# Queries from raw tokens and centred weights, keys once per head, value products and a weight spread moved

### What does this kernel compute?

```python
# x (4, 512, 128), ctx (4, 154, 128), mask (4, 512, 154); H = 16 heads, DK = 8, D = 128
def xattn0(query, key, value, mask, Wq, Wk, Wv, Wu, bu):
    scale = DK ** 0.25
    q = einsum('bsd,hdk->bhsk', query, Wq) / scale
    k = einsum('bsd,hdk->bhsk', key, Wk) / scale
    v = einsum('bsd,hdk->bhsk', value, Wv)
    scores = where(mask == 0, -1e9, einsum('bhsk,bhtk->bhst', q, k))
    out = einsum('bhst,bhtk->bhsk', softmax(scores), v)
    return heads_joined(out) @ Wu + bu

x = x + tanh(g_xattn[0]) * xattn0(layernorm(x), ctx, ctx, mask, ...)
x = x + tanh(g_ffn[0]) * moe_ffn(layernorm(x))        # top 2 of 8 experts, silu
x = x + tanh(g_xattn[1]) * xattn1(layernorm(x), ctx)  # K_hat = cos((y @ Wk + bk) @ Wr + br)
x = x + tanh(g_ffn[1]) * fp8_linear(layernorm(x))
```

### What was edited?

Keys are computed once per head (one product of 128 columns instead of four) and split into `k_hi` and `k_lo` in that compact form; a new product with 0/1 matrices (`copies`) copies the parts to their rows in PSUM, and both halves are then evacuated and laid into `kdiag` by four engines' steps. The tokens are transposed raw, the query weights are multiplied by the centring matrix, and the norm's scale is applied when ScalarE evacuates the compact queries; the f16 parts are then transposed by TensorE and copied to `qst`. The values' weights arrive by a transfer of their own on the other queue, behind the mask. `kc`, `z` and `cen` use another PSUM bank, and in the lists `kc` now stands behind the key blocks on ScalarE and waits for the second tile's queries, `cen` stands behind `max`. `v1` moves from behind `gate` to ahead of `proj`, and `w_up:0:3` from behind `khat` to ahead of `sc:1:2`. GpSimd clears `kdiag` and VectorE no longer does. The initial `warm` products go from 9 to 7, and short ones of 128 columns (`fill`) stand between the first steps.

```diff
@@ -286,28 +296,30 @@
...
             "tensor": listed("""
-                warm:7:9 kx xn0_t vx xn0_t:1 q q:0:1 q:1 row kc row:0:1 z cen max row:0:2 row:0:3 sc sc:0:1 row:1
+                warm:7:7 kx x_t fill:7:3 wq fill:7:7 k_cp fill:7:4 q q:1 vx fill:0:2 q_t fill:0:5 row q_t:1
+                row:0:1 kc z max cen row:0:2 row:0:3 sc sc:0:1 row:1
                 av max:0:1 row:1:1 row:1:2 sc:0:2 av:0:1 row:1:3 max:1 sc:0:3 sc:0:4 av:0:2 av:0:3 av:0:4 sc:1
-                sc:1:1 max:1:1 proj av:1 sc:1:2 sc:1:3 av:1:1 xn1_t sc:1:4 av:1:2 av:1:3 av:1:4 up up:0:1 wqk
-                proj:1 gate v1 up:0:2 down up:0:3 xn1_t:1 down:0:1 gate:1 up:1 down:0:2 down:0:3 up:1:1 up:1:2 x2_t
+                sc:1:1 max:1:1 v1 proj av:1 sc:1:2 sc:1:3 av:1:1 xn1_t sc:1:4 av:1:2 av:1:3 av:1:4 up up:0:1 wqk
+                proj:1 gate up:0:2 down up:0:3 xn1_t:1 down:0:1 gate:1 up:1 down:0:2 down:0:3 up:1:1 up:1:2 x2_t
                 down:1 s1 up:1:3 down:1:1 down:1:2 down:1:3 p1_t x2_t:1 o1 s1:1 warm:7:4 p1_t:1 warm:7:1 o1:1 xq
                 warm:7:8 xq:1 y1 warm:7:4 y1:1
                 """),
             "vector": listed("""
-                norm0 mask rq xn0 xn0:1 k_rows k_dve k_dve:0:1 q k_dve:0:2 vr q:0:1 row row:0:1 q:1 max row:0:2
+                norm0 k_lo mask rq k_back q_lo k_f k_f:0:1 k_f:0:2 k_f:0:3 q_lo:1 q_back row
+                row:0:1 k_b:0:0 max vr row:0:2
                 scales row:0:3 row:1 max:0:1 row:1:1 max:1 row:1:2 row:1:3 attn max:1:1 proj norm1 xn1 xn1_t w_fp8
                 attn:1 proj:1 norm1:1 gate xn1:1 pick xn1_t:1 down down:0:1 down:0:2 gate:1 down:0:3 pick:1 norm2
                 down:1 s1 down:1:1 down:1:2 down:1:3 norm2:1 p1_t o1 s1:1 norm3 sum:1 p1_r:1 xn3 p1_t:1 peak o1:1 norm3:1
                 xq_e xq_w xn3:1 xq peak:1 xq_e:1 xq_w:1 xq:1 yb x4 yb:1 x4:1
                 """),
             "scalar": listed("""
-                wk wq idents kx xn0_t xn0_t:1 vhi q k_act:0:3 q:0:1 q:1 kc gates z cen sc sc:0:1 w_up w_up:0:1
-                sc:0:2 sc:0:3 sc:0:4 w_up:0:2 sc:1 sc:1:1 sc:1:2 sc:1:3 xn1_t sc:1:4 khat w_up:0:3 up up:0:1 wqk
+                idents k_hi x_t wq k_front q_hi q_hi:1 q_front q_both:1 k_b:0:2 k_b:0:3 kc vhi gates z cen sc sc:0:1 w_up w_up:0:1
+                sc:0:2 sc:0:3 sc:0:4 w_up:0:2 sc:1 sc:1:1 w_up:0:3 sc:1:2 sc:1:3 xn1_t sc:1:4 khat up up:0:1 wqk
                 gate v1 up:0:2 xn1_t:1 up:0:3 up:1 gate:1 up:1:1 x2_t up:1:2 up:1:3 s1 p1_t x2_t:1 s1:1 p1_t:1 xu
                 xq xu:1 xq:1 ys ys:1
                 """),
             "gpsimd": listed("""
-                ident norm0 centre bias x_bu sums bias:1 bias_r zred w_lo w_lo:0:1 w_lo:0:2 norm1 w_gate w_fp8
+                ident centre zeros norm0 bias bias:1 k_b:0:1 sums x_bu bias_r zred w_lo w_lo:0:1 w_lo:0:2 norm1 w_gate w_fp8
                 w_lo:0:3 norm1:1 norm2 v1 norm2:1 norm3 xq norm3:1 xq:1
                 """),
...
@@ -322,6 +334,7 @@
         def _(sp):
             sp.dma_start(x_sb[:, :, :].rearrange("p s d -> p (s d)"), x[:, :]).then_inc(x_in, 16)
             sp.dma_start(mask_sb[:, :, :].rearrange("p s t -> p (s t)"), mask[:, :]).then_inc(mask_in, 16)
+            sp.dma_start(wv0[:, :], w_v[:, :]).then_inc(wv0_in, 16)
             sp.dma_start(ctxw_sb[:, :], w_ctx[:, :]).then_inc(ctxw_in, 16)
             sp.dma_start(rest_sb[:, :], w_rest[:, :]).then_inc(rest_in, 16)
...
+            def zeros(*_):
+                nc.gpsimd.memset(kdiag[:, :, :, :].rearrange("p g j t -> p (g j t)").bitcast(F32), 0.0
+                                 ).then_inc(kdiag_zero, 1)
+                nc.gpsimd.memset(v_col[:], 0.0)
+                nc.gpsimd.memset(bias_rest[:], 0.0)
+                nc.gpsimd.memset(one_col[:], 0.0).then_inc(pool_zeros, 1)
...
+            def key_blocks_back(_, j):
+                pool.wait_ge(bias_ready, ST)
+                pool.wait_ge(k_back_set, 1)
+                r = slice(ROWS * j, ROWS * j + ROWS)
+                nc.gpsimd.tensor_copy(kdiag[r, 2:NG, j, :], k_st[r, 2:NG, :]).then_inc(k_pool_rest, 1)
+                pool.wait_ge(k_pool_rest, 1)
...
-            def keys(*_):
+            def keys_high(*_):
+                act.wait_ge(k_mm, 1)
+                nc.scalar.activation(k_hi[:, :], ps[:, KB, 0:T], ACT.Copy, scale=QK_SCALE).then_inc(k_hi_set, 1)
+            def front_keys(*_):
                 act.wait_ge(ctx_in, 16)
-                act.wait_ge(k_mm, 1)
-                nc.scalar.activation(k_hi[:, :, :], quarters(ROWB), ACT.Identity, bias=cst("one")
-                                     ).then_inc(k_hi_set, 1)
...
+                if j == 2:
+                    act.wait_ge(k_back_set, 1)
                 r = slice(ROWS * j, ROWS * j + ROWS)
...
-            def key_weights(*_):
-                act.wait_ge(ctx_in, 16)
-                act.wait_ge(pool_zeros, 2)
-                spread(wk_x, wk0).then_inc(wkx_set, 1)
-
-            def query_weights0(*_):
-                act.wait_ge(first_in, 16)
-                act.wait_ge(pool_zeros, 2)
-                spread(wq_x, w_a("wq0")).then_inc(wqx_set, 1)
+                nc.scalar.activation(kdiag[r, 2:NG, j, :], k_st[r, 2:NG, :], ACT.Copy).then_inc(k_rest, 1)
...
+            def copy_x(*_):
+                act.wait_ge(x_tr, 1)
+                nc.scalar.activation(x_t[:, :, :].rearrange("p s q -> p (s q)"), ps[:, XB, 0:ST * P], ACT.Copy
+                                     ).then_inc(x_t_set, 1)
+            def centred_query_weights(*_):
+                act.wait_ge(wq0_mm, 1)
+                nc.scalar.activation(wq0_c[:, :], ps[:, WQB, 0:P], ACT.Copy, scale=QK_SCALE).then_inc(wq0_set, 1)
+            def queries_high(s, _):
+                act.wait_ge(q_mm[s], 1)
+                act.wait_ge(kept_set, 1)
+                act.wait_ge(parts_zero, 1)
+                dst = q_parts[:, s, :, :].rearrange("p g c -> p (g c)")
+                nc.scalar.activation(in_parts(dst, Q_HIGH),
+                                     q_place(s).rearrange("p (b k) -> p b k", k=DK).unsqueeze(2).broadcast_to(
+                                         [P, H, 2, DK]), ACT.Copy, scale=rstd_q[:, s:s + 1]).then_inc(q_hi_set[s], 1)
+            def front_queries(s, _):
+                act.wait_ge(q_turned[s], 1)
+                nc.scalar.activation(qst[:, s, 0:2, :].rearrange("p g q -> p (g q)"),
+                                     bank(QFRONTB[s]).bitcast(F16)[:, 0:2 * P], ACT.Copy).then_inc(q_front[s], 1)
+            def all_queries(s, _):
+                front_queries(s, _)
+                act.wait_ge(q_turned[s], 2)
+                nc.scalar.activation(qst[:, s, 2:NG, :].rearrange("p g q -> p (g q)"),
+                                     bank(QBACKB[s]).bitcast(F16)[:, 0:2 * P], ACT.Copy).then_inc(q_back[s], 1)
...
-            def key_rows(*_):
+            def keys_low(*_):
                 dve.wait_ge(k_hi_set, 1)
-                nc.vector.scalar_tensor_tensor(out=k_st[:, :, :], in0=k_hi[:, :, :], scalar=cst("k_part"),
-                                               in1=quarters(ROWB), op0=ALU.mult, op1=ALU.add).then_inc(k_st_set, 1)
+                nc.vector.scalar_tensor_tensor(out=k_lo[:, :], in0=ps[:, KB, 0:T], scalar=QK_SCALE, in1=k_hi[:, :],
+                                               op0=ALU.mult, op1=ALU.subtract).then_inc(k_lo_set, 1)
+            def back_keys(*_):
+                dve.wait_ge(k_copied, 1)
+                nc.vector.tensor_scalar(k_st[:, 2:NG, :], ps[:, ROWB + 2:ROWB + NG, 0:T], cst("one"), None, ALU.add
+                                        ).then_inc(k_back_set, 1)
...
+            def key_blocks_front(_, j):
+                if j == 0:
+                    dve.wait_ge(k_front_set, 1)
+                    dve.wait_ge(kdiag_zero, 1)
                 r = slice(ROWS * j, ROWS * j + ROWS)
-                nc.vector.tensor_copy(kdiag[r, :, j, :], k_st[r, :, :]).then_inc(k_ready, 1)
+                nc.vector.tensor_copy(kdiag[r, 0:2, j, :], k_st[r, 0:2, :]).then_inc(k_ready, 1)
...
+                nc.vector.tensor_copy(kdiag[r, 2:NG, j, :], k_st[r, 2:NG, :]).then_inc(k_rest, 1)
...
             def query_scale(*_):
                 dve.wait_ge(rstd_ready[0], 1)
                 dve.wait_ge(peak_ready, 1)
-                settled(nc.vector.scalar_tensor_tensor(out=rstd_q[:, :], in0=any_kept[:, :], scalar=0.0,
-                                                       in1=rstd[:, 0, :], op0=ALU.is_gt, op1=ALU.mult))
...
-            def query_norm(s, _):
-                scale(0, s, x_sb[:, s, :], xn[:, 0, s, :], rstd_q[:, s:s + 1])
+                nc.vector.scalar_tensor_tensor(out=rstd_q[:, :], in0=any_kept[:, :], scalar=0.0, in1=rstd[:, 0, :],
...
-            def query_parts(s, k):
-
-                dve.wait_ge(q_hi_set[s], k + 1)
-                nc.vector.scalar_tensor_tensor(out=q_rows(qst, s, k), in0=q_rows(q_hi, s, k), scalar=cst("q_part"),
-                                               in1=q_place(s, k), op0=ALU.mult, op1=ALU.add
```

(150 more changed lines are left out.)

113 lines of the change are left out of this document (49 added, 64 removed).

### What does the profiler show before the change?

The page is one execution under the profiler, slowest core; times in us unless marked ns, Lnnn a source line. Parts: engine busy times, 40 slices in busy tenths (PEclk is TensorE's granted clock), DMA queues, the critical chain, the costliest instruction groups (busy, mean ns, idle before and its releaser), DMA issues.

```text
span 55.1 us, 1467 instructions; the slowest of 8 cores (53.8 to 55.1 us)
## 1 busy us (share of the span) xinstructions
PE 46.9 (85%) x544; PEld 34.5 (63%) x544; DVE 37.4 (68%) x120; ACT 30.2 (55%) x70; POOL 24.6 (45%) x54
## 2 busy tenths in 40 slices
PE   4999089797999999799999999999999795997500
PEld 2338049565767677466789999999998572533000
DVE  2851749989898175962694775769868859776840
ACT  0850397944099649817699975305569323234310
POOL 5967450009988899707350920000291042282200
PEclk9999999999999999999999999999999999999999
DMA  0595999997000000000000000000000000000011
GB/s 0 129 259 113 249 278 333 351 345 263 5 12 0 0 0 0 12 0 0 0 0 12 6 6 0 0 0 12 0 6 0 0 0 0 0 0 0 0 48 48
DMA packets 1591, 3.42 MB, mean 62 GB/s; under 512 B 176, under 2 KB 1200, under 8 KB 1328
## 3 DMA queue, kind: packets, MB, share of 16 engines
q1 hardware_dynamic: 1296, 3.05, 19.4%
q10 hardware_dynamic: 288, 0.28, 1.6%
HBM read 3.20 MB, written 0.13 MB: 61 GB/s over the span
## 4 chain that ended last, share of the span: by engine, by line
PE 57%; DVE 17%; DMA 9%; ACT 5%; issue 5%; POOL 1%; ACTq 1%; DVEq 0%
PE ps L1087 12%; DMA first_sb<-w_first 9%; PE ps L1023 9%; PE ps L954 4%; PE ps L957 4%; PE ps L1069 4%; PE ps L991 3%; PE ps L1070 3%; PE ps L1071 3%; DVE acc L782 3%; PE ps L996 2%; DVE inv_sum L732 2%; DVE kdiag L679 2%; DVE k_st L664 2%; DVE x L819 1%
## 5 line engine op out<-in xcount | busy, mean ns | idle before, releaser
L364 POOL TENSOR_TENSOR rstd<-mv,half_neg 128x1 f32<-128x1 f32 (+1 forms) x7 | 4.1, 582 | 14.4 <-DVE mv L645 14.3
L1143 PE MATMUL ps<-const-float32-0.0 128*128 128x512 bf16 x26 | 8.2, 458 | 0.8 <-PEq L1218 0.8
L1087 PE MATMUL ps<-w_sb,h_sb 128*128 128x128 f32 x64 | 8.4, 279 | 0.0
L547 ACT ACTIVATE probs<-ps 128x512 f32<-128x512 f32 x10 | 5.6, 596 | 5.0 <-PE ps L996 4.6
L1087 PEld LDWEIGHTS ps<-w_sb,h_sb 128*128 128x128 f32 x64 | 7.6, 192 | 0.2 <-issue 0.2
L710 DVE TENSOR_REDUCE neg_max<-ps 128x4 f16<-128x616 f32 x8 | 6.3, 803 | 0.8 <-PE ps L957 0.7
L782 DVE SCALAR_TENSOR_TENSOR acc<-ps,wx,acc 128x128 f32<-128x128 f32 x14 | 4.9, 351 | 1.6 <-PE ps L1087 1.1
L572 ACT ACTIVATE h_sb<-ps 128x512 f32<-128x512 f32 x8 | 4.6, 589 | 2.2 <-PE ps L1071 2.1
L1069 PE MATMUL ps<-xn_hi,w_hi 128*128 128x128 f16 x32 | 5.7, 219 | 0.0
L1071 PE MATMUL ps<-xn_hi,w_lo 128*128 128x128 f16 x32 | 5.7, 219 | 0.0
L1070 PE MATMUL ps<-xn_lo,w_hi 128*128 128x128 f16 x32 | 5.7, 219 | 0.0
(11 more groups left out here) (191 smaller groups left out, 109.1 us busy)
## 6 DMA issues: line engine op xcount, KB each, us to landing
w_sb<-w SPq DMA_DIRECT2D x2, 1024.0 KB, 9.9
rest_sb<-w_rest SPq DMA_DIRECT2D x1, 263.5 KB, 6.2
ctxw_sb<-w_ctx SPq DMA_DIRECT2D x1, 193.0 KB, 5.9
mask_sb<-mask SPq DMA_DIRECT2D x1, 154.0 KB, 4.6
ctx_wk_sb<-ctx_wk ACTq DMA_DIRECT2D x1, 148.5 KB, 3.0
x_sb<-x SPq DMA_DIRECT2D x1, 128.0 KB, 2.8
first_sb<-w_first ACTq DMA_DIRECT2D x1, 128.0 KB, 5.2
out<-x SPq DMA_DIRECT2D x2, 64.0 KB, 1.5
```

The costliest lines, as they stand in the source:

```text
L547: nc.scalar.activation(probs[:, s, u, :], bank(SCB + n % 2), ACT.Exp).then_inc(probs_ready, 1)
L1087: last = nc.tensor.matmul(down_place(s, e), h_sb[:, s, 2 * e + c, :], w2_sb[:, 2 * e + c, :], start=(c == 0), stop=(c == 1))
L1143: nc.tensor.matmul(bank(idle), zero.broadcast_to([P, P]), zero.broadcast_to([P, 4 * P]), start=True, stop=True)
```

### What were the times without the change?

| | |
|---|---|
| time, median of 3 runs (lowest to highest) | 56.89 us (56.51 to 57.07) |
| the profiled execution: its own time | 56.89 us |
| its span, slowest of 8 cores (53.8 to 55.1) | 55.1 us |
| busy PE / PE weight loads | 46.9 us (85%) / 34.5 us (63%) |
| busy DVE, ACT, POOL | 37.4 us (68%), 30.2 us (55%), 24.6 us (45%) |
| chain that ended last, by engine | PE 57%, DVE 17%, DMA 9%, ACT 5%, issue 5% |
| first row scores (L954) begin | 10.65 us |
| first exponential (L547) begins | 15.04 us |

### Did it help?

The kernel now needs 3.4% more time.

The changed kernel takes 58.83 us (median of 4 runs, 58.41 to 59.91), the kernel before 56.70 us on the same chip (4 runs, 56.49 to 57.07). The ratio is 1.034 with a 95% interval from 1.030 to 1.039: slower by some 2 us. The ratios of this document leave out every run in which one of the two dies (cores 0 to 3, 4 to 7) lagged the other at a lower granted clock, or which took over 1.5% more than the fastest run of its kernel, here the one of 59.91 us; the medians are those of all runs.

The account below looks back on a forecast made before the run. The prediction took a chain through small steps to bound the kernel up to about 13.5 us, then mostly TensorE. Its terms, 0.4 + 0.4 + 0.1 = 0.9 us, led from 56.89 to 56.0 us, range 55.1 to 57.0 us.

Parts of the forecast that it names:

- First row scores at 8.8 us, 1.8 us sooner: Kernel start: halved weights' transfer and shorter float32 products let first row scores begin about 8.8 us, some 1.8 us sooner.
- z_k at 12.3 us, the third group 0.4 us sooner: Ahead of the third row-score group: z_k comes at about 12.3 us on ScalarE, moving that group only 0.4 us sooner.
- v1, the values' product of the second attention, gives 0.4 us and the moved spread of expert weights 0.1 us: Later part: v1 fills TensorE's wait ahead of proj, 0.4 us; the moved weight spread starts the first silu sooner, 0.1 us.
- The strongest way to slower: Kernel start: ScalarE's longer list delays z_k by a microsecond, or the clock falls; time 57.6 us, chance of slower 0.13.

### Why was the prediction wrong?

The forecast was 56.0 us, faster; measured were 58.83 us, slower. The main cause is the order of steps around z and cen, two products of the second attention: TensorE's list puts the third group of row scores behind cen, cen waits for z_k (the evacuation of z), and z_k stands on ScalarE behind two query evacuations and two key blocks. The time from the first row scores to the first exponential grew from 4.39 to 6.01 us on every core with the full clock, and from the first row scores to the end from 42.12 to 43.33 us. With z behind the third group, cen behind the first scores and nothing else changed, that stretch is 42.73 us, no core's clock fell, and the kernel took 56.71 us (median of ten runs; 0.996 of the kernel before by the six runs that had no late core).

- *First row scores at 8.8 us, 1.8 us sooner.* This step failed. They begin at 9.72 us on average instead of 9.90 us, so 0.18 us sooner, and on the latest core at 10.86 instead of 10.65 us, so later. 8.8 us is what the best cores reach (8.60 and 8.96), while the 10.65 us it was set against is the latest core of the kernel before. The shorter products did save: the query product begins 0.55 us sooner on average. But from it to the row scores it is now 2.67 us instead of 2.30, through the evacuation, the transposes, a second evacuation and four key copies.
- *z_k at 12.3 us, the third group 0.4 us sooner.* This step failed with it. The chain from the first row scores to z_k was sized rightly, 3.5 us (12.3 - 8.8), measured 3.49. It had to be compared with the 2.06 us that the same stretch took before; the sum compared two clock times of unlike cores. So 1.4 us lost in the stretch, with 0.18 us gained ahead of it, became a gain of 0.4: z_k moved from 11.96 to 13.21 us on average, 1.25 us later.
- *v1, the values' product of the second attention, gives 0.4 us and the moved spread of expert weights 0.1 us.* Right in size. In the kernel before, these moves alone shortened the part behind the first exponential by 0.53 us (37.73 to 37.20) and the time to 0.988 of it. In the changed kernel that part is 0.41 us shorter, but this is not theirs alone, as it is 37.76 us, not shorter at all, once z and cen are moved back.
- *The strongest way to slower: ScalarE's list delays z_k by a microsecond, or the clock falls; 57.6 us.* Both happened, z_k by 1.25 us on average, and the price was too low because the time is that of the slowest core. Two effects on single cores come on top. First, TensorE thins out while it waits for kz (which z is computed from) and z_k, to 0.73 and 0.94 us busy of 2 on the two traced cores that lost their clock, and the granted clock then fell to half (1.2 GHz). By the mean clock this happened on 5 of 32 cores; on the two traced ones it cost 1.66 us by the end, against cores that kept it. With those waits filled by idle products, or shortened by moving z and cen, no mean clock of 112 cores was under 0.979, and with the waits filled the time fell from 58.83 to 58.36 us. Second, only seven idle products stand ahead of the keys instead of nine. They end at 3.9 us, where TensorE then waits up to 0.9 us for the context, and on single cores its products run at the 1.2 GHz rate to 8 us and longer; the first row scores then begin at 10.8 to 10.9 us. (Of two cores that got the context at the same time, the one with the slow products began them 0.92 us later.) With nine, none of 16 traced cores of the changed kernel began later than 10.07 us, and runs without a fall took 57.55 us; with seven and the waits filled, 58.36 us. Against the kernel before, whose latest core begins at 10.65 us, the late core is only 0.2 us later.

The slowest core adds up as follows. Where no clock falls, the row scores of the latest core begin 0.21 us later and everything behind them takes 1.21 us more, together 1.42 us; measured with the waits filled were 58.36 against 56.89 us, 1.47 more. A fall adds up to 1.66 us: in the profiled run the last sum of the slowest core begins at 55.80 instead of 52.77 us, 3.03 later, and the times are 59.91 and 56.89 us.

Moving z and cen gives back 0.60 of the 1.21 us on every core (with nine idle products ahead, 57.55 us without a fall become 56.94) and ends the falls. That the median is as low as 56.71 us has a third part: six of its ten runs had no late core, which the edit, standing behind the first row scores, cannot have changed; the four with one took 57.6 to 57.8 us, 0.7 us less than the 58.36 us of the filled waits. Nine idle products alone leave the median of all runs at 58.49 us, because the clock still falls; both edits give 56.94 us without the slower second group of runs.

The other 0.61 us, over the kernel before, are not shown by a run. The trace says where they go. The stretch to the first exponential is still 4.97 us instead of 4.39, as ScalarE copies cen ahead of that exponential. The second group of scores then waits 0.46 us on TensorE for the same copy, and this takes back what moving v1 and the spread gives. Moving cen and its copy further back was not tried, nor was another order of ScalarE's list.

What stays open: with the same start, moving z and cen alone had a late core in 4 of 10 runs, the waits filled in 4 of 4. Only the profiled runs show how a core started, so that these are all the same lateness is argued from their spans (10.9 + 4.97 + 37.76 us to the last sum and 2.3 us from there to the last instruction give the 55.9 us seen).

The Trainium skill ("TensorE: Matmul & The Clock Gate", section "What you observe") gives 107 ns between products of 128 columns in the slow state and 56 ns in the fast one. The traces agree: in the chain of waits of the changed kernel the seven idle products of 128 columns ahead of the key copies (L1234) take 0.75 us on core 5 and 0.41 us on core 6, so 107 and 59 ns each.

```profile
6.95 0.75 PE ps L1234 x7
```

```profile
5.01 0.41 PE ps L1234 x7
```

The same page ("What's actually happening") says that the moment of the rise differs between runs of one kernel; here it differed between the cores of one run, from about 3.7 to 9.4 us with seven idle products ahead of the keys.

### What carries over to other kernels?

Compare a stretch with the same stretch of the same core, not a planned clock time with that of the slowest core, and take the mean over cores for what all share. Follow an edit to the end of the kernel, too: of the 1.04 us that moving z and cen gave by the first exponential, 0.44 us were lost again behind it. When a step gets a longer list ahead of it on one engine, look for all that stands behind its consumer on the others: in-order lists make an unrelated product hold up the critical one. Where a kernel runs on eight cores and the slowest counts, a wait of half a microsecond on TensorE may cost little on average and still set the time, through the clock of one core in a run.

### What did the runs show of the hardware?

The row of the granted clock does not show the slow rate at the start: core 7 of the changed kernel reads 1.000 over the whole span, while its products run at the 1.2 GHz rate to beyond 8 us. The rate there is to be read from the durations.

TensorE waited 1.06 us for kz and 0.46 us for z_k, with work between the two, and on some cores the granted clock then fell to half for some 3 us. Over the three kernels that kept these waits (the changed one, the one without the 21 idle products between the first steps, the one with nine idle products ahead of the keys) 18 of 128 cores had a mean clock of 0.951 to 0.970; four of them are in traces and show this fall. Over the three that did not keep them (waits filled, z and cen moved, the same with nine idle products) none of 160 was under 0.979. A fall is not tied to these waits alone: in the kernel before, one core of 192 had 0.964, and with only v1 and the weight spread moved one of 32 had 0.963, neither in a traced run. Cores with the same pattern at the same times (0 and 2 of the changed kernel: first row scores at 9.90 and 9.89 us) went different ways, so a single trace without a fall does not show that the pattern is harmless.
